# Two operand buffers for the closing products, and the short group's column adds ahead of the first norming

### Which function is being tuned?

```python
x_drop = x * (u >= 0.1) / 0.9
x1  = layernorm(x + adj @ x_drop)                       # first layer
deg = clip(sum(adj, axis=1) + 1, 1)
z   = concat([x1, (adj @ x1 + x1) / deg], axis=1) @ W + b
out = relu(z)
out = out / max(norm(out, axis=1), 1e-12)
result = layernorm(x1 + out)                            # second layer
```

### Which lines change?

`operands` is the first or the second half of `sums`, by the parity of the group. So the fills for group q wait for `times_w(q - 2)` and not for `times_w(q - 1)`. And for q = 1 alone VectorE does the column adds ahead of `normalise(0)`; for the later groups the order stays.

```diff
-        operands = sums[:, 0:2, :]
+        operands = [sums[:, 0:2, :], sums[:, 2:4, :]]
@@ scalar
-                if q >= 1:
-                    act.wait_ge(z_done, q)
-                nc.scalar.copy(operands[D:2 * D, 0, :], X1T[D:2 * D, :]).then_inc(x1t_out, 1)
-                nc.scalar.copy(operands[0:D, 1, :], X1T[0:D, :]).then_inc(x1t_out, 1)
+                if q >= 2:
+                    act.wait_ge(z_done, q - 1)
+                nc.scalar.copy(operands[q % 2][D:2 * D, 0, :], X1T[D:2 * D, :]).then_inc(x1t_out, 1)
+                nc.scalar.copy(operands[q % 2][0:D, 1, :], X1T[0:D, :]).then_inc(x1t_out, 1)
@@ vector
-            for q, m in enumerate(order):
-                if q >= 1:
-                    normalise(q - 1)
-                g = grouped[0]
+            def close_columns(q):
+                g, m = grouped[0], order[q]
                 dve.wait_ge(block_used, group_end[g])
                 dve.wait_ge(col_out, grouped_in_steps)
                 dve.wait_ge(low_out, NB - 1)
-                if q >= 1:
-                    dve.wait_ge(z_done, q)
-                nc.vector.tensor_tensor(operands[0:D, 0, :], COL[g % 2][0:D, :], agg2[0:D, m, :],
+                if q >= 2:
+                    dve.wait_ge(z_done, q - 1)
+                nc.vector.tensor_tensor(operands[q % 2][0:D, 0, :], COL[g % 2][0:D, :], agg2[0:D, m, :],
                                         ALU.add).then_inc(agg_ready, 1)
...
                 grouped[0] += 1
+
+            for q in range(PAIRS):
+                if q == SHORT:        # SHORT = 1
+                    close_columns(q)
+                    normalise(q - 1)
+                elif q >= 1:
+                    normalise(q - 1)
+                    close_columns(q)
+                else:
+                    close_columns(q)
                 if q >= 1:
                     finish(q - 1)
@@ tensor, times_w
-                                                    operands[:, par, nodes],
+                                                    operands[q % 2][:, par, nodes],
```

More of the change, by code:

```diff
@@ L40 @@
 STAGE = 4
+SHORT = 1
 XU_AFTER = (2, 4, 6)
@@ L506, in _ @@
                 dve.wait_ge(low_out, NB - 1)
-                if q >= 1:
-                    dve.wait_ge(z_done, q)
-                nc.vector.tensor_tensor(operands[0:D, 0, :], COL[g % 2][0:D, :], agg2[0:D, m, :],
+                if q >= 2:
+                    dve.wait_ge(z_done, q - 1)
+                nc.vector.tensor_tensor(operands[q % 2][0:D, 0, :], COL[g % 2][0:D, :], agg2[0:D, m, :],
                                         ALU.add).then_inc(agg_ready, 1)
-                nc.vector.tensor_tensor(operands[D:2 * D, 1, :], COL[g % 2][D:2 * D, :], agg2[D:2 * D, m, :],
-                                        ALU.add).then_inc(agg_ready, 1)
+                nc.vector.tensor_tensor(operands[q % 2][D:2 * D, 1, :], COL[g % 2][D:2 * D, :],
+                                        agg2[D:2 * D, m, :], ALU.add).then_inc(agg_ready, 1)
                 grouped[0] += 1
+            for q in range(PAIRS):
[7 more added lines that the diff above has]
+                    close_columns(q)
                 if q >= 1:
```

### What did one profiled run look like?

How to read it: one execution, slowest core, us unless ns; L and a number is a source line. 1 busy time by engine, 2 the same in 40 slices (tenths; PEclk the granted TensorE clock), 3 DMA queues, 4 the chain that set the end, 5 groups by cost and what they waited for, 6 DMA issues and landing times.

```text
span 986.3 us, 11838 instructions
## 1 busy us (share of the span) xinstructions
PE 932.9 (95%) x4992; PEld 336.6 (34%) x4992; DVE 741.1 (75%) x621; ACT 49.6 (5%) x97; POOL 1.8 (0%) x10
## 2 busy tenths in 40 slices
PE   5779899999999999999999999999999999998993
PEld 1122225433333333333333333333333333344441
DVE  4789999999997969596774865837747795818777
ACT  2100000000000000000000000000000000012111
POOL 0000000000000000000000000000000000000000
PEclk9899999999999999999999999999999999999997
DMA  9999999999999899988999989699799877989941
GB/s 364 408 422 420 421 421 412 375 407 386 401 355 406 315 404 372 423 335 336 418 357 414 361 322 418 269 400 401 293 383 422 316 267 285 316 336 362 421 153 28
DMA packets 57669, 353.23 MB, mean 358 GB/s; under 512 B 14352, under 2 KB 14352, under 8 KB 15376
## 3 DMA queue, kind: packets, MB, share of 16 engines
q1 hardware_dynamic: 49296, 350.38, 88.8%
q10 hardware_dynamic: 8320, 2.10, 0.9%
HBM read 350.36 MB, written 2.10 MB: 357 GB/s over the span
## 4 chain that ended last, share of the span: by engine, by line
PE 78%; DMA 10%; DVE 9%; issue 1%; SPq 1%; ACT 0%; DVEq 0%
PE psum L545 51%; PE psum L554 23%; DMA adj_slots<-in_adj 8%; DVE sums L376 4%; DMA adj_slots<-in_u 2%; PE psum L648 1%; SPq L254 1%; PE psum L633 1%; PE psum L602 1%; PE psum L568 1%; PE psum L574 1%; DVE sums L372 0%; SPq L241 0%; DVE sums L383 0%; DVE feats L465 0%
## 5 line engine op out<-in xcount | busy, mean ns | idle before, releaser
L545 PE MATMUL psum<-adj_slots,feats 128*64 128x512 f32 x2048 | 679.1, 601 | 34.0 <-DMA adj_slots<-in_adj 24.0
L376 DVE TENSOR_TENSOR sums<-sums,adj_slots 128x2048 f32<-128x2048 f32 x224 | 513.0, 2290 | 25.9 <-DMA adj_slots<-in_adj 8.1
L602 PE MATMUL psum<-adj_slots,feats 128*64 128x512 f32 x960 | 420.8, 593 | 0.0
L545 PEld LDWEIGHTS psum<-adj_slots,feats 128*64 128x64 f32 x2048 | 214.3, 138 | 459.1 <-issue 383.9
L554 PE MATMUL psum<-adj_slots,feats 128*64 128x512 f32 x1088 | 254.7, 592 | 0.2 <-DVE feats L416 0.2
L554 PEld LDWEIGHTS psum<-adj_slots,feats 128*64 128x64 f32 x1088 | 82.9, 137 | 152.2 <-issue 149.2
L602 PEld LDWEIGHTS psum<-adj_slots,feats 128*64 128x64 f32 x960 | 130.4, 137 | 0.4
L431 DVE TENSOR_TENSOR agg<-psum,agg 128x512 f32<-128x512 f32 (+1 forms) x49 | 33.8, 689 | 121.4 <-PE psum L554 108.7
L372 DVE TENSOR_TENSOR sums<-adj_slots 128x2048 f32<-128x2048 f32 x16 | 36.7, 2293 | 6.7 <-DMA adj_slots<-in_adj 4.9
L299 ACT COPY agg<-psum 128x512 f32<-128x512 f32 x16 | 9.4, 586 | 588.9 <-PE psum L545 462.0
L407 DVE TENSOR_TENSOR sums_folded<-psum,feats 128x256 f32<-128x256 f32 x16 | 6.8, 422 | 39.4 <-PE psum L574 39.4
(11 more groups left out here) (47 smaller groups left out, 174.2 us busy)
## 6 DMA issues: line engine op xcount, KB each, us to landing
adj_slots<-in_adj SPq DMA_DIRECT2D x330, 1024.0 KB, 8.5
adj_slots<-in_x SPq DMA_DIRECT2D x4, 512.0 KB, 14.8
adj_slots<-in_u SPq DMA_DIRECT2D x4, 512.0 KB, 15.5
out<-feats ACTq DMA_DIRECT2D x8, 256.0 KB, 4.7
w_par<-in_w SPq DMA_DIRECT2D x6, 16.0 KB, 17.1
bias<-in_b SPq DMA_DIRECT2D x1, 32.0 KB, 14.0
```

The source lines that it names most:

```text
L376: nc.vector.tensor_tensor(sums[:, :, :], sums[:, :, :], blk, ALU.add).then_inc(summed, 1)
L545: yield nc.tensor.matmul(UP[k % 2][h * D:(h + 1) * D, :], feats[:, v.j * TPB + t, 0:D], blk[:, t, :], start=not seen[h], stop=not todo[h])
L602: done = nc.tensor.matmul(LOW[k % 2], feats[:, v.j * TPB + t, D:2 * D], adj_slots[:, v.slot, t, :], start=not lows, stop=lows == lows_todo ...
```

### How long did it take before?

| what | value |
|---|---|
| median of 3 runs | 989.22 us (988.5 to 990.16) |
| profiled execution: its own time, its span | 988.07 us, 986.3 us |
| TensorE matmuls (PE) busy | 932.9 us (95%) |
| VectorE (DVE) busy | 741.1 us (75%) |
| ScalarE (ACT) busy | 49.6 us (5%) |
| HBM read over the span | 350.36 MB, 357 GB/s with what was written |
| share of the chain that ended last: PE, DMA, DVE | 78%, 10%, 9% |

### What was predicted before the run?

TensorE was taken to bound the closing part until 962.37 us, then VectorE. Removing holes of 1.37 + 2.70 = 4.07 us, less a new one of about 1.0, left 3.1 us: 986.1 us, range 984.8 to 987.5.

### What happened to the run time?

The edit hardly moved the run time (+0.14%).

Over 22 runs of each kernel the changed one has a median of 990.14 us (989.39 to 991.67), the one before 989.21 us (987.45 to 990.35). The ratio is 1.0014, with a 95% interval of 1.0008 to 1.0020: slower by a little, where 986.1 us was forecast. The profiled execution took 990.15 us with a span of 988.4 us (988.07 and 986.3 before). The times of the kernel before spread in two clusters, eight from 987.45 to 988.02 us and thirteen from 988.99 to 990.35 us with one between them, and its profiled execution (988.07 us) stands at the upper end of the lower one.

The account below looks back on a forecast made before the run.

Parts of the forecast that it names:

- the two TensorE holes: Start of the closing part: 1.37 us before turning x1 over for the third group, 2.70 us before the second times_w; both removed.
- a new one of about 1.0 us: TensorE ahead of the third times_w: VectorE's column adds end at 905.8 us, TensorE would want it at 904.85; 3.1 us left.
- Afterwards TensorE needs 12.9 us for a group and VectorE 10.8, so nothing more is lost: Groups after the third times_w: VectorE needs less time per group than TensorE, so the remaining 3.1 us gain lasts.
- The tail: End of the closing part, from 962.39 us on: keeps its order and length and moves up whole.
- The loads bind nowhere here: Closing part: the sync queue waits for slots, and DMA is done 40 us ahead of the end.
- The strongest way to the other side: Column adds delay VectorE's norming past 887.24 us, the third times_w moves by under 2 us; time 987.7 us.
- slower: Whole kernel: the outcome that the change makes it slower, beyond the within-0.2% case; chance 0.02.

### Why was the prediction wrong?

**The main cause.** The closing part works through eight groups; in each TensorE multiplies blocks and then by W (`times_w`), VectorE norms the rows, and a store takes the result out. The changed kernel is not faster because VectorE waits 8.4 us, in the fourth group, for a result buffer whose store has not landed. There are two result buffers; the store that must free the second one was issued at 907.85 us and landed 32.1 us later, at 939.95 us. With six result buffers in the changed kernel this wait is gone and it takes 984.75 us and not 990.14, while the same six buffers leave the kernel before at 989.17 us (989.09 beside it).

**Why the stores became slow.** A store here is 1040 packets, nearly all of 256 bytes. While loads are queued without a gap, the two queues are served packet for packet: 560 load packets and 560 store packets from 930 to 940 us. At 56 packets per us a store needs 1040 / 56 = 18.6 us, although its 0.26 MB would be 0.6 us at the 420 GB/s of that stretch. The Trainium skill says so on the page "DMA: Bandwidth & Descriptors", section "Queues, rings and completion order": a DMA engine takes turns between queues packet by packet. The trace agrees in that the packets of the two queues come out equal, 560 against 560; how many of them an engine takes in one turn it does not show.

In the kernel before TensorE stood still for 2.7 us at 893 us and freed no slots meanwhile, and the loads had gaps (340 GB/s from 890 to 900 us, 421 in the changed kernel). The first store, issued at 897.9 us, slipped through them and landed in 6.2 us. In the changed kernel it took 24.0 us, of which 3.5 to 4 passed before its first packet, and the second stood behind it: the first landed at 921.1 us, and the second 18.8 us after it. The removed hole was what had let the first store out.

Two runs of the changed kernel, both with two result buffers, show this from both sides. With the results in contiguous rows of 2 KB a store has 144 packets, lands in at most 8.3 us beside the same loads, and the kernel takes 983.89 us. With the loads paused once until the first store had landed, that store took 4.8 us and the kernel 984.88 us.

**The holes and their worth.** The prediction took the two TensorE holes, 1.37 + 2.70 = 4.07 us, less a new one of about 1.0 us ahead of the third `times_w`, which was to run at 905.8 us. That was right: it ran at 905.75 us where 908.92 stood before, 3.17 us against a forecast of 3.1, and 2.95 us of lead lasted behind it. The new hole was 1.43 us in the timeline.

**The step that failed** is the one after it: "Afterwards TensorE needs 12.9 us for a group and VectorE 10.8, so nothing more is lost". It counted only VectorE's work. It left out that VectorE's last step of a group waits for the store of two groups back, a wait that it put at nothing without a reason and that measured 8.4 us.

How much room there was can be estimated from the traces. From the start of VectorE's last step for the fourth group to the sixth `times_w` its own work takes 9.57 us (939.97 to 949.54). In the kernel before that `times_w` ran at 947.51 us, so the step could have started as late as 937.94. The store that it needs landed at about 932.5 us (908.6 + 23.9): 5.4 us of room. The change used it up from both ends. TensorE came 2.95 us earlier, and the store landed 7.4 us later, 5 us too late together. The wait of the third group in the changed kernel, 3.8 us, still fell into such room.

**What the wait cost.** The `times_w` behind the one at 931.64 us was due one group later, at 931.64 + 12.92 = 944.56 us. It ran at 949.54 us, 4.98 us late, because VectorE needs its 9.57 us from the landing on: it writes the result, norms the fifth group and adds the columns of the sixth. In the same stretch ScalarE issues the late store and only then copies x1 for the sixth group, so TensorE idled 2.24 us, and 0.67 us more ahead of `times_w`, for VectorE's column adds. The granted clock fell behind the first of these holes. The windows of the changed kernel (third last column: granted clock):

```profile
940.00:942.00 2.00, 0.42 (x2) 0.00 (x0) 1.83 (x4) 0.58 (x1) 0.00 (x0) 1.00 0.75 248
942.00:944.00 2.00, 1.34 (x16) 1.34 (x18) 1.90 (x4) 0.58 (x2) 0.00 (x0) 0.75 0.68 159
944.00:946.00 2.00, 2.00 (x10) 0.78 (x8) 1.65 (x4) 0.21 (x1) 0.00 (x0) 0.50 0.01 2
946.00:948.00 2.00, 2.00 (x12) 0.65 (x10) 1.90 (x3) 0.00 (x0) 0.00 (x0) 0.89 0.00 0
```

0.50 is the lower of the two levels, 1.2 GHz instead of 2.4. Under it sixteen block products took 4.76 us (3.60 elsewhere) and the sixteen matmuls that turn x1 over 1.68 us (1.04): 1.80 us of TensorE's time. So 2.24 + 0.67 + 1.80 = 4.71 of the 4.98 us are seen on TensorE. But the clock is no cost of its own here. The chain from the landing to 949.54 us runs over VectorE alone but for one 0.22 us step of ScalarE, and at full clock TensorE would only have waited for the column adds some 1.8 us longer. The tail, from the norming of the seventh group on, is 23.9 us as before, as forecast.

**"The loads bind nowhere here"** was true of the loads themselves and wrong as a statement on DMA: paused for about 3 us they opened no hole on TensorE, but their queue decided when the stores landed.

**The strongest way to the other side**, as the prediction saw it, was that VectorE's norming starts later, for 987.7 us. It did not start later (887.14 against 887.24 us). A way above 989 us was not seen, and "slower" had a chance of 0.02.

**Which half does it.** With two operand buffers alone the kernel took 989.54 us, no measurable difference. With the new order alone it took 992.46 us, ratio 1.0033. The order removes the 2.7 us pause, and with it the first store's way out, and brings the third `times_w` forward only to 907.75 us (905.75 with the whole change), so there is less to set against a wait of 8.7 us.

**The size of the gain once the wait is gone** is larger than the 3.1 us forecast: 4.3 us by the medians with six buffers. The forecast read its 3.1 us from a profiled execution of 988.07 us and took them off the median, 989.22. From 988.07 us the six buffers' 984.42 to 985.08 us are 3.0 to 3.65 us away. In the two profiled executions it is 3.7 us of span (986.3 to 982.6), of which 2.9 us arise in the closing part; the other 0.8 us stood already at its start (turning x1 over first began at 864.97 us before and at 864.14 us there). Where these come from, and what makes most executions of the kernel before longer than the profiled one, was not tried.

### What carries over to other kernels?

When a hole is closed, ask what used it: here it was the only time in which a store of 256-byte rows could get past queued loads. Before calling an engine's stage "so much work per period", list its waits for buffers that a DMA must free, and compare the landing times with the latest start that the engine behind allows, after the change and not before it. Here 5.4 us of room were not enough, since the change moved both ends. A store that runs beside heavy loads should have long rows (144 packets against 1040 made it land in 8 us instead of 32), or enough buffers that nobody waits for it.

### What did the runs show of the hardware that was not expected?

- Two queues on the same DMA engines shared by packets and not by bytes: 560 to 560 packets from 930 to 940 us in the changed kernel, 4.06 MB to 0.14 MB.
- A TensorE hole of 4.29 us, with two operand buffers alone, went with a granted clock of 0.50 from within the hole on, for nearly 7 us (about 893.8 to 900.6 us), in which a `times_w` took 3.68 us instead of 1.97. In the profiled execution of the kernel before, two holes of 1.37 and 2.70 us with 4 us of products between them left the clock at 1.00.
- Whether the clock falls in some executions and not in others is a hint only. Of the ten executions with two operand buffers alone the three longest (990.14 to 990.45 us) had a mean granted clock of 0.987 to 0.989, the other seven 0.989 to 0.992. Of the thirty executions of the kernel before that were taken beside the experiments, the 17 above 989 us had 0.9905 on average and the 13 below it 0.9915, with values that overlap. No trace shows one of the 17. With six result buffers the times of that kernel spread in the same way (987.49 to 988.21 and 989.13 to 989.57 us), so the stores do not make the spread.
